# VectorE in place of GpSimd multiplies three chunks' attention values with their spread reciprocals

### What does this kernel compute?

```python
q = layernorm(x) @ wq + bq;  k = ctx @ wk + bk;  v = ctx @ wv + bv    # 16 heads of 16
score = jnp.einsum('bhqd,bhkd->bhqk', q, k) / 4.0
align = jax.nn.softmax(score, axis=-1)
ctx = jnp.einsum('bhqk,bhkd->bhqd', align, v)
x = x + ctx @ wo + bo
e = argmax(mean(layernorm(x)) @ Wr + br)
x = x + relu(layernorm(x) @ W1[e] + b1[e]) @ W2[e] + b2[e]
```

### What was edited?

The six multiplies, two for each of the first three chunks, leave GpSimd's queue. VectorE does each of them, on the same operands, behind one of its maxima: the items at places 48 and 54 of the chunk's 132, counted as for the reciprocals, which stay at place 30. Ahead of each VectorE waits for the eight transfers of the spread reciprocals. GpSimd still waits for the products before it goes on to the next chunk's denominators.

```diff
     FLAT_AT = 30
+    SPREAD_AT = (48, 54)
...
                     pool.dma_start(rec_rows[h * D:(h + 1) * D, :, :],
                                    rec_dram[n, h::HB, :].rearrange("(o b) q -> o b q", o=1).broadcast_to([D, CB, QC])
                                    ).then_inc(rec_in_s, 16)
-                pool.wait_ge(rec_in_s, (n + 1) * HB * 16)
-                for b in range(CB):
-                    cols = slice(n * QC, (n + 1) * QC)
-                    pool.tensor_tensor(att[:, b, cols], att[:, b, cols], rec_rows[:, b, :], ALU.mult).then_inc(norm_s, 1)
                 if n + 1 < NC - 1:
                     pool.wait_ge(norm_s, (n + 1) * CB)
...
                 if c >= 0 and r == FLAT_AT:
                     flat(c)
+                if c >= 0 and r in SPREAD_AT:
+
+                    b = SPREAD_AT.index(r)
+                    cols = slice(c * QC, (c + 1) * QC)
+                    dve.wait_ge(rec_in_s, (c + 1) * HB * 16)
+                    dve.tensor_tensor(att[:, b, cols], att[:, b, cols], rec_rows[:, b, :], ALU.mult).then_inc(norm_s, 1)
```

### What did one profiled run look like?

The page is one execution under the profiler, slowest core; times in us unless marked ns, Lnnn a source line. Parts: engine busy times, 40 slices in busy tenths (PEclk is TensorE's granted clock), DMA queues, the critical chain, the costliest instruction groups (busy, mean ns, idle before and its releaser), DMA issues.

```text
span 771.8 us, 14884 instructions
## 1 busy us (share of the span) xinstructions
PE 749.4 (97%) x6087; PEld 403.7 (52%) x6087; DVE 597.9 (77%) x795; ACT 534.5 (69%) x991; POOL 83.5 (11%) x111
## 2 busy tenths in 40 slices
PE   5999998999999999999999999999999998899998
PEld 4754444444444444444444444444444445679988
DVE  3758889999999999999999999999992328544341
ACT  3612287888888888988888888888889662173550
POOL 5411133000000030000011000002100000053000
PEclk9999999999999999999999999999999988799999
DMA  9898870010101010010010100001000000030011
GB/s 235 213 161 212 230 252 21 11 26 6 29 2 31 24 37 29 3 29 23 10 42 18 29 6 25 23 10 40 2 9 2 8 1 9 8 108 1 28 35 49
DMA packets 23908, 39.31 MB, mean 51 GB/s; under 512 B 4731, under 2 KB 13764, under 8 KB 23840
## 3 DMA queue, kind: packets, MB, share of 16 engines
q1 hardware_dynamic: 21086, 34.04, 17.0%
q0 software_dynamic: 1792, 4.18, 1.9%
q10 hardware_dynamic: 962, 0.14, 0.1%
HBM read 22.27 MB, written 13.50 MB: 46 GB/s over the span
## 4 chain that ended last, share of the span: by engine, by line
PE 93%; DVE 4%; DMA 1%; ACT 1%; issue 1%; SPq 0%; DVEq 0%
PE ps L1195 28%; PE ps L1175 22%; PE ps L1157 17%; PE ps L1265 3%; PE ps L1230 3%; PE ps L1132 2%; PE ps L1371 2%; PE ps L1370 2%; PE ps L1369 2%; PE ps L1354 2%; PE ps L1349 2%; PE ps L1350 2%; PE ps L1115 2%; PE ps L1121 1%; DVE part_max L923 1%; PE ps L1091 1%
## 5 line engine op out<-in xcount | busy, mean ns | idle before, releaser
L923 DVE TENSOR_REDUCE part_max<-ps 128x2 f32<-128x804 f32 x512 | 482.8, 990 | 38.4 <-PE ps L1157 30.7
L793 ACT ACTIVATE r_p<-ps 128x512 f32<-128x512 f32 (+1 forms) x832 | 441.7, 596 | 87.7 <-PE ps L1175 70.7
L1195 PE MATMUL ps<-r_p,v_all 128*32 128x256 f32 (+2 forms) x3200 | 253.4, 399 | 0.7 <-ACT r_c L773 0.3
L1175 PE MATMUL ps<-r_kq 50*128 50x512 f32 (+1 forms) x832 | 229.2, 458 | 1.7 <-ACT r_p L793 1.6
L1157 PE MATMUL ps<-r_kq 48*128 48x402 f32 x1024 | 218.2, 397 | 3.4 <-DVE part_max L923 3.3
L1175 PEld LDWEIGHTS ps<-r_kq 50*128 50x128 f32 (+1 forms) x832 | 107.5, 180 | 118.9 <-ACT r_p L793 89.9
L1157 PEld LDWEIGHTS ps<-r_kq 48*128 48x128 f32 x1024 | 99.5, 184 | 84.4 <-issue 44.8
L1195 PEld LDWEIGHTS ps<-r_p,v_all 128*32 128x32 f32 (+1 forms) x3200 | 68.0, 108 | 102.5 <-issue 66.4
L1060 DVE TENSOR_TENSOR hid<-r_c,hid 128x512 fp32r<-128x512 f32 x32 | 24.4, 774 | 36.7 <-ACT hid L822 36.6
L835 ACT ACTIVATE r_c<-ps,b_sb 128x512 f32<-128x512 f32 x32 | 22.1, 689 | 28.4 <-PE ps L1354 28.3
L1023 DVE TENSOR_TENSOR xs<-ps,xs 128x256 f32<-128x256 f32 x16 | 6.8, 424 | 41.8 <-PE ps L1230 41.8
(11 more groups left out here) (110 smaller groups left out, 486.3 us busy)
## 6 DMA issues: line engine op xcount, KB each, us to landing
r_kq<-q_terms SPq DMA_DIRECT2D x32, 192.0 KB, 3.7
r_kq<-k_terms SPq DMA_DIRECT2D x8, 600.4 KB
q_terms<-q_part SPq DMA_DIRECT2D x8, 512.0 KB, 4.5
k_terms<-k_part SPq DMA_DIRECT2D x4, 800.5 KB, 11.3
xs<-in_x SPq DMA_DIRECT2D x4, 512.0 KB, 13.0
q_terms<-q_part SPq DMA_DIRECT2D x8, 256.0 KB, 4.7
xs<-in_x POOLq DMA_DIRECT2D x1, 2048.0 KB, 12.9
r_c<-r_c SPq DMA_DIRECT2D x64, 32.0 KB
```

Source lines behind the costliest of these rows:

```text
L793: act.activation(probs[0:rows, s % PR, j, :], ps[0:rows, e % NE, :], ACT.Exp, scale=SCALE).then_inc(prob_s, 1)
L923: dve.reduce_max(part_max[:, unit % 2, :, j, t, quarter], ps[:, bank:bank + 2, 0:MW], AX.X).then_inc(max_s, 1)
L1175: pe.matmul(ps[0:rows, e % NE, :], kpack[half, pair, kt * P:kt * P + rows], qbuf[half, pair, :], start=True, stop=True).then_inc(score_s, 1)
L1195: last = pe.matmul(ps[j * COL:(j + 1) * COL, V_BANK, cols], v, probs[0:rows, s % PR, j, cols], start=(kt == 0), stop=(kt == KT - 1 and par ...
```

### How fast was the old version?

| what | value |
|---|---|
| median of 3 runs | 775.25 us |
| the profiled execution's own time | 773.54 us |
| its span in the trace | 771.8 us |
| granted TensorE clock, mean | 0.986 |
| TensorE (PE) busy | 749.4 us, 97% of the span |
| VectorE (DVE) busy | 597.9 us, 77% |
| ScalarE (ACT) busy | 534.5 us, 69% |
| GpSimd (POOL) busy | 83.5 us, 11% |
| line 923, VectorE's maxima | 512 of them, 482.8 us |
| line 698, GpSimd's multiplies | 6 of them, median 1284 ns |

### What was expected?

The prediction took TensorE as setting the attention stage's pace, with VectorE nearly as tight. Six multiplies at 0.45 us of stall, 2.7 us, on top of 775.2 us gave 777.9 us, 8 times in 10 between 776.2 and 779.4 us.

### Did it help?

The kernel now needs 2.4% more time.

| | kernel before | with the change |
|---|---|---|
| first timing, 4 executions each | 774.28, 774.99, 775.25, 776.35 us | 785.08, 795.44, 795.50, 795.94 us |
| ratio of the first timing | | 1.0239, interval 1.0171 to 1.0307 |
| second timing, later | median 776.13 us, 17 executions | median 775.96 us, 12 executions |
| ratio of the second timing | | 1.000, interval 0.9962 to 1.0039 |

In the first timing the kernel was 20 us slower; when the same two kernels were timed again no difference was left. Medians are of all executions, but the ratios leave out those over 1.5% above the fastest of their kernel, which takes the long ones of the second timing out (four of the kernel before, one with the change) and none of the four of the first, since these four lie together.

A forecast was written before the change was run, and what follows sets the result against it.

The forecast's parts named there:

- The maxima on VectorE and TensorE's strict queue bound the attention stage: Attention stage, 32.90 us per unit: TensorE, busy 32.86 us, sets the pace in strict order; VectorE, busy 30.83 us, is nearly as tight.
- Taking the multiplies from GpSimd gives nothing back: Attention stage: nobody waits for GpSimd's six multiplies of about 1.28 us, so removing them takes nothing from the path.
- Each multiply delays VectorE by 0.6 us and waits for no transfer: VectorE among the maxima: each added multiply delays it 0.6 us; reciprocals land before 276.6 us, the first multiply comes near 286 us.
- A stall of TensorE of 0.45 us each, 2.7 us in all: TensorE behind each moved multiply: a stall of 0.3 to 0.6 us, 0.45 us in the middle, 2.7 us for six.
- The rest of the kernel stays as it was, at 775 us: Everything outside the moved multiplies: taken as a fixed 775.2 us, with the cost of the change put on top.
- The time could end not slower if idle time took up the multiplies: Attention stage: VectorE's 2 us idle per unit and TensorE's slack absorb the multiplies, giving 775.5 us; chance within 0.3% was 0.38.

### Why was the prediction right or wrong?

**The main cause of the measured 20 us is not the moved multiplies.** It is a loss of TensorE's clock between 123 and 184 us, before the first moved multiply at 311 us: the granted clock was 0.50 (1.2 GHz) for some 60 us, and two units took 25.6 us longer than before. It follows an idle stretch of TensorE of 2.83 us (2.49 us in the kernel before), which both kernels have, because GpSimd's 16 bias adds hold VectorE's 128x16 copy of the negated maxima for about 3 us instead of 0.17 us. With the adds held back until that copy was done, the changed kernel took 772.0 us, its traced execution kept the clock there, and none of its 10 executions took over 773.84 us; the kernel before with the same edit took 768.6 us. The change isn't needed for the loss: with GpSimd's adds made later and the multiplies still on GpSimd, the traced execution ran at half clock for some 27 us from the same place. Of 42 later executions of the kernel before as it is, 7 took 795.5 to 800.9 us at a mean granted clock of 0.951 to 0.953; none of these was traced. Timed again, the change took 775.96 us against 776.13 us, ratio 1.000 (0.9962 to 1.0039).

Point by point:

- *The maxima on VectorE and TensorE's strict queue bound the attention stage.* Right: an operation of 0.68 us between two maxima lengthened its unit by 0.37 to 0.50 us in every trace with the change, and TensorE waited 0.22 us for a maximum behind one of them.
- *Taking the multiplies from GpSimd gives nothing back.* Right: in the kernel before, ten dense maxima took 9.66 us beside GpSimd's multiplies and 9.68 us in the next unit without them, and with the multiplies gone no unit became shorter.
- *Each multiply delays VectorE by 0.6 us and waits for no transfer.* Right: each is 0.68 us long, the first starts at 311.03 us, when the maximum ahead of it is about to end (311.11 us), and the next maximum starts 0.60 us after it.
- *A stall of TensorE of 0.45 us each, 2.7 us in all.* Right in size: the six units grew by 0.41 + 0.49 + 0.44 + 0.45 + 0.40 + 0.48 = 2.67 us between the two traces, and by 2.57 us between the two kernels with the adds held back. As a stall it is shown only in part: TensorE's recorded idle time grew by 1.16 us in these units, in both pairs, and where the rest lies isn't shown. In the repeated timing the 2.7 us don't appear; its interval of 0.4% either way is 3 us, so it can't tell them from nothing.
- *The rest of the kernel stays as it was, at 775 us.* This is the step that failed. The forecast took the kernel before as a fixed 775.2 us and put the cost of the change on top; its range of 776.2 to 779.4 us has no term for a loss of clock elsewhere. What that term measured in the first timing is 25.6 us near 123 to 184 us, less 6.1 us given back at the end. The kernel before didn't stay at 775 us either: its later executions ran from 769.5 to 800.9 us. The sign was in its trace, a TensorE idle stretch of 2.49 us near 121 us, in a unit of 35.4 us among units of 32.9 us, outside the stretch that was looked at, and, near 650 us, half clock behind an idle stretch of 2.42 us. The first timing's 795.5 us thus lay far outside the range; the repeat's 775.96 us lies 0.24 us below it.
- *The time could end not slower if idle time took up the multiplies.* The repeat came out level, but not for that reason: its trace still shows the longer units.

What stays open: why all four executions of the first timing with the change were long (three at 795.4 to 795.9 us and one at 785.1 us), when 1 of 12 was later, and none of the four of the kernel before. Chance alone fits poorly: 9 of 42 later executions of the kernel before took 783 us or more, and four in a row at that share would come about once in 500 times (an estimate that takes executions as independent). The engines' work is the same until GpSimd's first multiply, at 276 us in the kernel before; the transfers ahead of GpSimd's adds landed at moments from 111.6 to 113.1 us in five traces. A condition of the chip at that time, or one that met the changed program alone, would fit; no run here tells these apart. That the clock is lost behind the idle stretch is shown in four traces; what sets the 3, 27 or 60 us at half clock is not.

### What carries over to other kernels?

When a time moves by seven times what the edit can account for, line the two traces up by an operation that each unit has once, and see in which interval the time lies; here it lay some 190 us ahead of the edit. Then time both kernels again, with more executions. Look through the kernel before for idle stretches of TensorE of a few us, also outside the stretch you change: the execution behind one can lose 20 us that another of the same program doesn't, and four executions that agree don't show that it can't. Here it paid to start bulk work on GpSimd when VectorE's short operation with two SBUF inputs was out of its way: one wait took 1.0% off the kernel before, and the changed kernel with it was 0.6% below the kernel before.

### What did the runs show of the hardware that was not expected?

- A 128x16 operation on VectorE was held not for one of GpSimd's adds (about 0.69 us each) but until the last of a row of back-to-back ones: 2.89, 3.04, 3.23, 3.36 and 3.80 us, each time ending within 0.04 us of the end of the last add.
- TensorE's clock fell behind idle stretches of 2.64 to 3.39 us and stayed at 1.2 GHz (0.50 granted) for some 3, 3, 27 and 60 us, although TensorE was busy for 100% of that time once it had resumed. The Trainium skill, page "TensorE: Matmul & The Clock Gate", section "What's actually happening", has an idle TensorE fall to 1.2 GHz and a busy one come back to 2.4 GHz. The traces agree on the fall (0.50 granted behind the idle stretch) and show the return once after 3 us and once after 60 us of busy time in the same program.
- The two long losses differ from the two short ones in when the clock fell. In the long ones it had fallen before TensorE resumed (0.69 granted from 123 to 124 us, resumed at 124.14 us; 0.52 from 125.0 to 125.5 us, resumed at 125.39 us), and the first pair of matmuls took 0.70 us. In the short ones TensorE resumed at 1.00, its first pair took 0.45 us, and the clock fell some 0.5 us later. Four traces show this together, not that one causes the other.
- The loss is partly given back later: the execution that lost 25.6 us early was 6.1 us faster from the last maxima to the end, at a granted clock of 1.00 and 0.92 where the other had 0.94 and 0.85. The seven traces agree: this last part took 182.3 us in both with a long early loss, with some 7 us of it at half clock, and 186.9 to 188.4 us in the five others, with some 17 to 21 us at half clock. Why the early loss should spare the late one isn't shown.
